# Edge order in the sum by source, and three orders of issue in a graph network kernel

### What does this kernel compute?

```python
    h = jnp.maximum(_layernorm(x, axis=-1), 0.0)
    x = x + _L1_gnn_ref(h, src, dst, ...)              # attention with four heads; its result is X2
    h = jnp.maximum(_layernorm(x, axis=-1), 0.0)
    x = x + _L2_gnn_ref(h, edge_index, nbr_w, self_w, b)
...
    def _L2_gnn_ref(node_feats, edge_index, nbr_w, self_w, b):
        src = edge_index[0]
        dst = edge_index[1]
        nbr_features = node_feats[dst]
        nbr_sum = jax.ops.segment_sum(nbr_features, src, num_segments=node_feats.shape[0])
        nbr_msg = jnp.tanh(nbr_sum @ nbr_w + b)
        self_msg = node_feats @ self_w
        return self_msg + nbr_msg
```

### What does the change do?

The sum by source takes the edge tiles from the last to the first. Each tile is now loaded in edge order from the table XD, which the sixth attention layer also writes (its running sums, so that only the last row of a run of equal destinations is whole). The layer norm's scale is multiplied by a flag that is 1 only for the last row of a run, so the other rows become zero, and after TensorE's turn a backward scan on VectorE spreads the last row over its run; this scan takes the place of ScalarE's copy from PSUM. A second row of masks for the backward direction is written when the edges are prepared. The gathers of destination rows go. The rows to be added have four buffers instead of two. In three places the order of TensorE's work changes: in `first_own_rows` the projection stands ahead of the turns of two pairs later; in `residual_messages` the projection, the bias and the store come one pair later than before, and the projection stands ahead of the turns; in `sum_by_source` all four turns of node tiles stand between the turns and the projection of the edge tiles.

```diff
@@ prepare_edges
+            v.tensor_copy(coming[:, 0:255], c.contB[:, 0, 0:255])
+            v.tensor_copy(coming[:, 255:256], c.runB[:, 255:256]).then_inc(S("coming"), 1)
...
+            sp.dma_start(c.goesNext.rearrange("(q j) -> q j", j=256), coming[0:QP, :]).then_inc(S("row_out"), 16)
@@ first_own_rows, TensorE
             for m in range(0, d.EM, 2):
-                turns(m + 4)
                 for g, b in pair(m):
                     pe.wait_ge(S("rT"), g + 1)
                     if g >= 2:
                         pe.wait_ge(S("rows_read"), g - 1)
                     rows_of(pe, psR[b], rT[g % 4], c.W0[:, 0, :], S("projected"))
+                turns(m + 4)
@@ gat_messages, VectorE
-                        if l == 4:
-                            v.wait_ge(S(f"x_out{b}"), (g - b) * 8 + 16)
-                        else:
+                        v.wait_ge(S(f"x_out{b}"), (g - b) * 8 + 16)
+                        if l == 5:
                             v.wait_ge(S(f"put{b}"), (g - b) * 32 + 16)
@@ gat_messages, ScalarE
-                if l == 4:
+                if l >= 4:
                     for b in pars:
                         g = m + b
                         act.wait_ge(S("x_sum"), g + 3)
                         act.dma_start(edge_rows(c.XD, g), k4(mix[b])).then_inc(S(f"x_out{b}"), 16)
+                if l == 4:
@@ residual_messages, VectorE (ScalarE's put likewise)
-                next_rows(pair(m - 2))
-            next_rows(pair((d.EM - 1) // 2 * 2))
+                next_rows(pair(m - 4))
+            for m in ((d.EM - 1) // 2 * 2 - 2, (d.EM - 1) // 2 * 2):
+                next_rows(pair(m))
@@ residual_messages, TensorE
+            def project(gb):
+                for g, b in gb:
+                    pe.wait_ge(S("hT"), g + 1)
+                    done_with(pe, "rows", g)
+                    rows_of(pe, psR[b], hT[b], c.W5[:], S("projected"))
...
                 sums(pair(m + 2))
                 back(pair(m + 2))
+                project(pair(m - 2))
                 for g, b in pair(m):
                     pe.wait_ge(S("r"), g + 1)
                     done_with(pe, "hT", g)
                     turn(pe, psM[b], r[b], c.ident[:], S("r_turned"))
-                for g, b in pair(m):
-                    pe.wait_ge(S("hT"), g + 1)
-                    done_with(pe, "rows", g)
-                    rows_of(pe, psR[b], hT[b], c.W5[:], S("projected"))
+            project(pair((d.EM - 1) // 2 * 2))
@@ sum_by_source, GpSimd
-                for k in range(K4):
-                    pool.indirect_dma_start(out=x[g % 4][:, k, :], out_offset=None, in_=c.X2,
-                                            in_offset=bass.IndirectOffsetOnAxis(ap=column(c.idxD, g, k), axis=0)
-                                            ).then_inc(S(f"slot{g % 4}"), 16)
...
-                    pool.indirect_dma_start(out=c.NS, out_offset=bass.IndirectOffsetOnAxis(ap=column(c.accI, g, k), axis=0),
-                                            in_=rows[b][:, k, :], in_offset=None, bounds_check=d.NP + MAC - 1,
+                    pool.indirect_dma_start(out=c.NS, out_offset=bass.IndirectOffsetOnAxis(ap=column(c.accI, EM - 1 - g, k), axis=0),
+                                            in_=rows[g % 4][:, k, :], in_offset=None, bounds_check=d.NP + MAC - 1,
                                             oob_is_err=True, compute_op=ALU.add).then_inc(S("put"), 16)
@@ sum_by_source, SyncE
+                    sp.dma_start(x[g % 4][:], edge_rows(c.XD, EM - 1 - g)).then_inc(S(f"edge_in{g % 4}"), 16)
...
+                    sp.dma_start(coming[b][:], spread_row(c.goesNext, EM - 1 - g)).then_inc(S(f"coming_in{b}"), 16)
@@ sum_by_source, VectorE
+            def last_scales(gb):
+                for g, b in gb:
+                    ln.recip(v, b, g)
+                for g, b in gb:
+                    v.wait_ge(S("ln_rs"), g + 1)
+                    v.tensor_tensor(ln.rs[b][:], ln.rs[b][:], chunk(lastF, EM - 1 - g, K4), ALU.mult).then_inc(S("flagged"), 1)
+                for g, b in gb:
+                    v.wait_ge(S("flagged"), g + 1)
+                    ln.shift(v, b, g)
+
+            def to_whole_run(g, b):
+                v.wait_ge(S(f"coming_in{b}"), g // 2 * 16 + 16)
+                v.wait_ge(S("turned"), g + 3)
+                if g:
+                    v.wait_ge(S("rT"), g)
+                v.tensor_tensor_scan(rT[b][:, ::-1], coming[b][:, ::-1], flat(psE[b])[:, ::-1], rT[1 - b][:, 0:1],
+                                     ALU.mult, ALU.add).then_inc(S("rT"), 1)
...
-                scales(ln, edges(m))
+                last_scales(edges(m))
                 scales(lnn, nodes(m))
                 for g, b in edges(m):
                     same_source(g, b)
                 for g, b in edges(m):
+                    to_whole_run(g, b)
+                for g, b in edges(m):
                     targets(g, b)
@@ sum_by_source, ScalarE
-                node_norm(*some[0])
-                for g, b in edges(m):
-                    act.wait_ge(S("turned"), g + 3)
-                    act.activation(flat(rT[b]), flat(psE[b]), ACT.Copy).then_inc(S("rT"), 1)
-                node_norm(*some[1])
+                for n, j in some:
+                    node_norm(n, j)
...
-                    if g > 1:
-                        act.wait_ge(S("put"), (g - 1) * 64)
-                    act.activation(rows[b][:], ps[b][:], ACT.Copy).then_inc(S("summed"), 1)
+                    if g > 3:
+                        act.wait_ge(S("put"), (g - 3) * 64)
+                    act.activation(rows[g % 4][:], ps[b][:], ACT.Copy).then_inc(S("summed"), 1)
@@ sum_by_source, TensorE
-                node_turn(*some[0])
+                for n, j in some:
+                    node_turn(n, j)
                 for g, b in edges(m):
                     pe.wait_ge(S("rT"), g + 1)
-                    rows_of(pe, psE[b], flat(rT[b]), c.W2n[:], S("edge_prod"))
-                node_turn(*some[1])
+                    rows_of(pe, psE[b], rT[b], c.W2n[:], S("edge_prod"))
...
-                for n, j in some[2:]:
-                    node_turn(n, j)
```

More of the change, by code:

```diff
@@ L136, in prepare_edges @@
         posi = sb("posi", [P, NP // P], I32)
-        going = sb("going", [P, 256], U8)
+        going, coming = sb("going", [P, 256], U8), sb("coming", [P, 256], U8)
         ps = st.enter_context(nc.psum_tensor("pe_ps", [P, 8, 128], F32))
@@ L171, in _ @@
             sp.dma_start(c.goesOn.rearrange("(q j) -> q j", j=256), going[0:QP, :]).then_inc(S("row_out"), 16)
+            sp.wait_ge(S("coming"), 1)
+            sp.dma_start(c.goesNext.rearrange("(q j) -> q j", j=256), coming[0:QP, :]).then_inc(S("row_out"), 16)
             sp.wait_ge(S("c0"), 1)
@@ L174, in _ @@
             sp.wait_ge(S("pos_out"), 16)
-            sp.wait_ge(S("row_out"), 32)
+            sp.wait_ge(S("row_out"), 48)
         @block.vector
@@ L1535, in gat_messages @@
         rows = two("rows", [P, K4, D + 8])
-        scrap = two("scrap", [P, 1])
+        scrap, scrap_act = two("scrap", [P, 1]), two("scrap_act", [P, 1])
         psA, psM, psR = bank("psA", [P, MAC]), bank("psM", [P, MAC]), bank("psR", [P, K4, 256])
@@ L1741, in _ @@
             for b in range(2):
-                for name in (["x0_out"] if l == 0 else ["x_out"] if l == 4 else []) + (["rows_out"] if l < 5 else []):
-                    act.dma_start(scrap[b][:], c.ident[:, 0:1]).then_inc(S(f"{name}{b}"), 16)
+                for name in (["x0_out"] if l == 0 else ["x_out"] if l >= 4 else []) + (["rows_out"] if l < 5 else []):
+                    act.dma_start(scrap_act[b][:], c.ident[:, 0:1]).then_inc(S(f"{name}{b}"), 16)
                     act.wait_ge(S(f"{name}{b}"), 16)
@@ L1970, in _ @@
                     act.activation(hT[b][:], psM[b][:], ACT.Copy).then_inc(S("hT"), 1)
-                put(pair(m - 2))
-            put(pair((d.EM - 1) // 2 * 2))
+                put(pair(m - 4))
+            for m in ((d.EM - 1) // 2 * 2 - 2, (d.EM - 1) // 2 * 2):
+                put(pair(m))
             for b in range(2):
@@ L2020, in sum_by_source @@
         x = each(4, "x", [P, K4, D])
-        r, rT, rw, rows = (each(2, n, [P, K4, D]) for n in ("r", "rT", "rw", "rows"))
+        r, rw = (each(2, n, [P, K4, D]) for n in ("r", "rw"))
+        rT, coming = each(2, "rT", [P, MAC]), each(2, "coming", [P, MAC], U8)
+        lastI, lastF = (st.enter_context(nc.sbuf_tensor(f"{S.tag}_{n}", [P, d.ET], F32)) for n in ("lastI", "lastF"))
+        rows = each(4, "rows", [P, K4, D])
         xn, rn, rnT, y = each(8, "xn", [P, K4, D]), each(4, "rn", [P, K4, D]), each(4, "rnT", [P, MAC]), each(4, "y", [P, K4, D])
@@ L2062, in adds @@
                 for k in range(K4):
-                    pool.indirect_dma_start(out=c.NS, out_offset=bass.IndirectOffsetOnAxis(ap=column(c.accI, g, k), axis=0),
-                                            in_=rows[b][:, k, :], in_offset=None, bounds_check=d.NP + MAC - 1,
```

(47 more changed lines are left out.)

### What did one profiled run look like?

One profiled execution on the slowest core, in us unless ns is written; L12 is line 12 of the kernel. 1 busy time (PEld: TensorE's weight loads), 2 busy tenths in 40 slices (PEclk: granted clock), 3 DMA queues, 4 the chain that ended last, 5 costly groups with the idle time before them and its releaser, 6 DMA issues. The chain is left out here.

```text
span 7072.4 us, 99453 instructions
## 1 busy us (share of the span) xinstructions
PE 4945.0 (70%) x24601; PEld 3430.1 (48%) x24601; DVE 4443.4 (63%) x12522; ACT 2923.0 (41%) x6444; POOL 3804.1 (54%) x3694
## 2 busy tenths in 40 slices
PE   0688865675775757746653466659999978888565
PEld 0466644543544435436432356656666644445333
DVE  4455544987897778867776667756666633367443
ACT  0566644162452533624540055546666623334000
POOL 4677752574472562741474778860110157755777
PEclk9999976897997979967885678879999989999787
DMA  2456434743735527425522456656666656789444
GB/s 74 133 176 121 123 133 145 237 131 102 230 90 173 172 64 236 131 85 178 158 77 80 134 129 144 143 129 242 253 257 253 239 174 215 214 282 345 149 152 137
DMA packets 803426, 1173.45 MB, mean 166 GB/s; under 512 B 119868, under 2 KB 408908, under 8 KB 803054
## 3 DMA queue, kind: packets, MB, share of 16 engines
q1 hardware_dynamic: 410604, 699.09, 30.1%
q0 software_dynamic: 142032, 236.74, 13.2%
q10 hardware_dynamic: 250516, 234.62, 9.7%
HBM read 573.33 MB, written 604.41 MB: 167 GB/s over the span
## 5 line engine op out<-in xcount | busy, mean ns | idle before, releaser
L1370 POOL DMA_INDIRECT source_rows<-hp_table,idxE x980 | 975.9, 996 | 446.4 <-issue 296.8
L2304 POOL COPY sagen_x_kept<-sagen_rx 128x512 f32<-128x512 f32 x98 | 95.3, 1010 | 833.5 <-DVE sagen_fin L2391 815.5
L2638 DVE TENSOR_TENSOR sage_gw<-sage_ring,invdeg 128x1024 f32<-128x1024 f32 (+1 forms) x147 | 154.1, 1048 | 594.8 <-DMA sage_ring<-r_x_table,sage_srcI 301.0
L2550 POOL DMA_INDIRECT sage_ring<-hidden_table,idxS x392 | 394.4, 1006 | 190.0 <-issue 116.1
L2805 PE MATMUL sage_psO<-sage_agg,Wn 128*128 128x512 f32 x784 | 406.9, 623 | 0.0
L1554 POOL TENSOR_TENSOR msg_gw<-source_rows,alpha 128x512 f32 (+1 forms) x147 | 150.3, 1041 | 440.7 <-PE msg_psA L1807 312.5
L2063 POOL DMA_INDIRECT sum_by_src<-bysrc_rows,accI x196 | 326.8, 1667 | 82.6 <-issue 67.5
L2786 PE MATMUL sage_psA<-ident,sage_gw 128*128 128x128 f32 x980 | 163.2, 315 | 269.2 <-DVE sage_gw L2638 268.8
L2712 ACT ACTIVATE sage_new<-sage_psO,bcol 128x512 f32<-128x512 f32 x147 | 101.0, 687 | 603.5 <-PE sage_psO L2805 603.5
L2646 DVE TENSOR_TENSOR_SCAN sage_agg<-sage_carried,sage_agg,sage_psA 128x512 f32<-128x512 uint8 x245 | 302.5, 1268 | 67.3 <-PE sage_psA L2786 63.5
L1806 PE MATMUL msg_psA<-ident,msg_gw 128*128 128x128 f32 x980 | 278.0, 317 | 94.8 <-DVE msg_hw L1562 89.6
(11 more groups left out here) (421 smaller groups left out, 15203.2 us busy)
## 6 DMA issues: line engine op xcount, KB each, us to landing
hp_table<-chain_hp SPq DMA_DIRECT2D x294, 256.0 KB, 2.4
msg_hd<-hp_table SPq DMA_DIRECT2D x294, 256.0 KB, 2.8
hp_table<-msg_rows ACTq DMA_DIRECT2D x245, 256.0 KB, 5.0
r_x_table<-sagen_rx SPq DMA_DIRECT2D x98, 512.0 KB, 2.6
hidden_table<-sagen_h0row SPq DMA_DIRECT2D x98, 512.0 KB, 5.9
hidden_table<-sagen_h1row SPq DMA_DIRECT2D x98, 512.0 KB, 3.5
hidden_table<-sage_rows ACTq DMA_DIRECT2D x98, 512.0 KB, 3.8
msg_extra<-x_of_dst_T SPq DMA_DIRECT2D x147, 256.0 KB, 4.2
```

The lines of the kernel that those rows point to most:

```text
L1370: pool.indirect_dma_start(out=rows[:, m * K4 + k, :], out_offset=None, in_=c.HP[l], in_offset=bass.IndirectOffsetOnAxis(ap=column(c.idxE, ...
L2550: pool.indirect_dma_start(out=ring[b][:, k, :], out_offset=None, in_=table, in_offset=bass.IndirectOffsetOnAxis(ap=column(srcI if s == 0 e ...
```

### How fast was the old version?

| what | value |
|---|---|
| median of 3 runs | 7085.44 us (7080.08 to 7088.07) |
| the profiled execution | 7074.22 us, span 7072.4 us |
| mean granted TensorE clock | 0.864 |
| PE busy | 4945.0 us, 70% |
| DVE busy | 4443.4 us, 63% |
| POOL busy | 3804.1 us, 54% |
| ACT busy | 2923.0 us, 41% |
| `first_own_rows` | about 1005 to 1210 us of the span |
| `residual_messages` | about 3130 to 3445 us |
| sixth attention layer, scatters | 3796 to 4065 us |
| `sum_by_source` | about 4070 to 4750 us |

### What was expected?

Each of three stages was taken as bound by its own loop over pairs of edge tiles. First own rows -30, residual messages -35, sum by source -15, store and mask +8 gave -72 us: about 7013 us, range 6965 to 7060.

### Did it help?

The edit saved 1.3% of the run time.

The kernel after takes 6991.84 us (median; 6988.41 to 6999.95), against 7086.75 us for the kernel before on the same chip: 94.9 us less, ratio 0.9869, 95% interval 0.9852 to 0.9886. The forecast was 7013 us with a range of 6965 to 7060.

A forecast was written before the change was run, and what follows sets the result against it.

The forecast's parts named there:

- The sum by source: In `sum_by_source`: 25 to 27 us a pair against 26; steady loop 5 us less, start and tail 10 more.
- The order in `first_own_rows`: In `first_own_rows`: projection ahead of the turns removes ScalarE's wait; 30 us off, with 75.9 us as ceiling.
- this ring: In `first_own_rows`: ScalarE waits for projection, projection for next turns, turns for ScalarE's normalizing; opening it takes 30 us off.
- the price of a filled pair of ScalarE: In `first_own_rows`: row copies and normalizing then fill ScalarE, so only 30 of the 75.9 us come off.
- The order in `residual_messages`: In `residual_messages`: the scan's 60.7 us wait behind a late projection shrinks, VectorE becomes the bound; 35 us off.
- the new place of the node turns: In `sum_by_source`: four node turns ahead of the edge products make source matmuls begin 3 to 5 us later.
- The scans: In `sum_by_source`: 49 scans of 1.28 us fit into VectorE's idle time.
- The extra store: Sixth attention layer: its row writes to DRAM share the DMA engines with the scatters; 7 us added.
- The 1 us for the second mask: The second row of masks, written when edges are prepared, adds 1 us.
- The strongest way to the other side: Whole kernel: longer TensorE chain, scatters 20 us slower, reorderings only 20 each, ending at 7140 us; slower had chance 0.04.
- its first price: In `sum_by_source`: the longer TensorE chain costs 3 us on each of 25 pairs, 75 us.

### Why was the prediction right, and where it missed?

The change takes 94.9 us off (7086.75 to 6991.84 us), and the main cause is the new order of TensorE's work in two stages outside the sum by source. With only the projection put ahead of the turns in `first_own_rows` the kernel took 53.3 us less; with only the later projection in `residual_messages` it took 40.7 us less. That is 94.0 us together, added up from two separate runs. The new sum by source, which is most of the code, and the extra store that it needs add nothing that these medians show; each ratio is uncertain by 12 to 14 us. The two traces put them at 15.5 us less for the stage and 5 to 7 us more for the layer ahead of it.

**The order in `first_own_rows`: the right mechanism, the wrong size.** The forecast said that ScalarE waits for the projection, that TensorE starts it only behind the next turns, and that these wait for ScalarE; opening this ring was to give 30 us, since ScalarE would be filled. It gave 53.3 us. The step that failed is the price of a filled pair of ScalarE: 30 us off leaves pairs of 6.8 us (8.0 us before, less 30 over 24), but in the trace after one normalizing starts 5.4 us after the other: 3.2 us for itself, 0.1 us until the first copy and 2.1 us for the copies and stores of two tiles. The mean is 5.8 us over the stage, some of it waits for the store of an earlier tile. This term is by far the largest miss: it was 23 us too small (30 against 53), and so was the forecast of the whole gain (72 against 95). That the two agree is partly luck, since the smaller misses cancel: the residual stage gave 6 us more than forecast, and what the sum by source and its store leave of the medians, 1 us, is 6 us less than the 7 forecast.

A part of the term that the forecast did not name is TensorE's clock. The granted clock in the stage was 0.67 before and 0.83 after, a mix of the levels of 1.2 and 2.4 GHz; the projection's matmul had a median of 422 ns before, and after it 364 ns for one half of the pairs and 275 ns for the other; the turn's fell from 421 to 273 ns. With the old order and eight filler matmuls for each pair in TensorE's idle time the clock was 0.96, and the kernel took 22.9 us less, though it did more work. So a higher clock in the old order gives back 22.9 of the 53.3 us, by shortening turn and projection inside the ring: ScalarE's wait for the projection fell from 41.0 to 20.9 us in a stretch of 100 us, and only the order took it away. The Trainium skill, "TensorE: Matmul & The Clock Gate", section "What's actually happening", says that the throttled level is the default and that activity releases it. The filler agrees as to the activity: it did no useful work, and the granted clock went from 0.67 to 0.96. What the new order would give at the old clock stays open.

**The order in `residual_messages`: right.** Forecast 35 us, with VectorE as the next bound; measured 40.7 us, and 34 us in the stage of the trace. VectorE's busy share of the loop went from 76% (164.9 of 218 us) to 89% (193.4 of 218 us), and the scan's wait behind the late projection from 60.7 to 16.7 us in the kernel after. Here too the clock rose, from 0.76 to 0.96, which the forecast did not count; how much of the 40.7 us is the clock's was not separated.

**The sum by source: right, as a balance of two large terms that it did not name at their size.** The forecast said that GpSimd's gathers and additions bound the loop, that without gathers the bound would be near, that the new place of the node turns would make the source matmuls begin 3 to 5 us later, and that a pair would take 25 to 27 us, the stage 15 us less. Measured: 3.5 us later (12.9 against 9.4 us after normalizing), 25.6 us a pair, 15.5 us less, of which 3.9 us lie in the steady loop and 11.6 us at its ends (5 and 10 were forecast). Before the change GpSimd was indeed filled: in 400 us of the loop its gathers, its additions and the idle time ahead of them add up to 402 us. What the small number hides the experiments show. Without gathers, and with the additions read from four row buffers instead of two, the kernel before took 79.4 us less, its stage 77.2 us less, a pair 22.4 us. With gathers gone but two buffers it was 46.2 us of the stage: ScalarE's copy into the buffer waited for the landing of the additions (49.5 us in 300), so the two new buffers are worth 31 us once the gathers are gone, a term that the forecast did not have. Four buffers with the gathers kept were not run. Against this stands the new order of the node turns: with them put back in the kernel after the kernel took 0.9779 of the time of before instead of 0.9869, some 63 us less, and the source matmuls began 8.9 us after normalizing. All four turns follow ScalarE's normalizing of the node tiles, 6.3 us of it, and TensorE's program may not go on to the edge projections meanwhile: in one pair they begin 4.0 us after the scans that feed them are done. The run put back ScalarE's share of this order too, so the 63 us are the price of both.

**The scans: nearly right.** The forecast put the 49 scans of 1.28 us into VectorE's idle time at no cost. The stage without gathers, without scans and with ScalarE's copies took 600.9 us; with scans, flags, the tiles in reverse and the old order of node turns it took 599.6 us. But the equality comes from the ends: the loop itself, from the first normalizing to the last, took 536.4 us without and 545.3 us with them, 22.4 and 22.7 us a pair. So scans, flags and whatever else differs between the two runs cost about 9 us of the loop; no run prices the scans alone. With scans and the turns put back VectorE is busy for 93% of the loop, so little room is left on it.

**The extra store: right in sign, near in size.** Forecast 7 us for the scatters; they span 267.8 us before, 275.1 us after, and 273.9 us in the other run with the store, against 269.1 to 269.9 us in the five runs without it: 4 to 7 us. The 1 us for the second mask is below what the traces can tell.

**The strongest way to the other side** did not come about, though its first price did: the longer chain of TensorE cost about 3 us a pair (25.6 against 22.7 us with the turns put back). It was paid from the gathers and buffers.

### What carries over to other kernels?

Cost a ring by adding up its filled engine's pair from the rows, here 3.2 + 0.1 + 2 x 1.05 us, instead of a guess of what is left; and when the engine that was waited for is TensorE, look at the granted clock of that stretch, since both orders that closed its gaps also raised it here (0.67 to 0.83, 0.76 to 0.96). A bound that is removed is worth what stands next behind it: the gathers, the row buffers and the place of the node turns each hid the next one, and a change that moves all three shows only their balance. A chain that no longer holds up the loop can still hold up its end: with four buffers the loop became 45 us shorter and the stage 31 us. In an engine's own program put first what another engine waits for, and fill in the independent work behind it: four node turns and their normalizing, placed ahead of a ready projection, cost 63 us here.

### What did the hardware show that was not expected?

Filler matmuls made a kernel faster: eight matmuls of the identity for each pair, 23 pairs, in TensorE's idle time raised the granted clock of the stretch from 0.67 to 0.96 and took 22.9 us off. The additions to DRAM need long to land: in the run without gathers and with four buffers GpSimd waited 91.9 us in 300 for the tile before, up to 6.2 us at a time, and its additions took 22.7 us a pair, as long as the whole loop (22.4 us). The Trainium skill, "DMA: Bandwidth & Descriptors", section "Anatomy of one DMA — SWDGE (gpsimd) path", puts most of the fixed cost of such a transfer into the receipt of the last write, and names HBM, the chip's DRAM, as the heaviest target. The waits show that landings are late, and no run here splits them into receipt and transfer.
